# The 64 absolute sums of the down weights, beside gate and up, taken by VectorE instead of ScalarE

### What is the reference?

```python
def _quant_weight(w):
    scale = jnp.clip(jnp.mean(jnp.abs(w)), EPS, None)
    wq = jnp.clip(jnp.round(w / scale), -1.0, 1.0) * scale
    return w + jax.lax.stop_gradient(wq - w)
...
def bitlinear(x, w):
    return jnp.einsum('btc,oc->bto', _quant_act(x), _quant_weight(w))
h = bitlinear(x, w_gate_up)
a, b = jnp.split(h, 2, axis=-1)
h = jax.nn.silu(a) * b
return bitlinear(h, w_down)
```

### What does the change do?

The 64 sums leave ScalarE's program. VectorE takes each instead with one reduction over the tile, with absolute values, placed in the period after its second ternary tile and ahead of its wait for Silu and of hst. The buffer that took ScalarE's unused elementwise output goes away. The loads, their order, their two buffers and their semaphores stay as they are.

```diff
     wd_s = [_sb(ph8, nc, f"wds{i}", [128, 2048]) for i in range(NDS)]
-    wd_dump = _sb(ph8, nc, "wd_dump", [128, 2048], BF16)
     wgu_i = _sb(ph8, nc, "wgu_i", [128, 2048], I32)
...
                 a.activation(g_st[f % 2][:], h_st[f % NHS][:], AF.Abs).then_inc(s_abs, 1)
-                for k in down_tiles(f):
-                    a.wait_ge(s_wds[k % NDS], 16 * (k // NDS + 1))
-                    if k:
-                        a.wait_ge(s_wda, k)
-                    a.activation(wd_dump[:], wd_s[k % NDS][:], AF.Abs,
-                                 accum_out=ppcol[:, 128 + k:129 + k]).then_inc(s_wda, 1)
...
                 if f + 2 < NF:
                     ternary(2 * f + 5)
+                for k in down_tiles(f):
+                    v.wait_ge(s_wds[k % NDS], 16 * (k // NDS + 1))
+                    v.reduce_sum(ppcol[:, 128 + k:129 + k], wd_s[k % NDS][:], axis=AX.X,
+                                 apply_absolute_value=True).then_inc(s_wda, 1)
                 v.wait_ge(s_silu, f + 1)
                 v.wait_ge(s_ub, f + 1)
```

### What does the profiler show before the change?

One profiled execution on the slowest core, in us unless ns is written; L12 is line 12 of the kernel. 1 busy time (PEld: TensorE's weight loads), 2 busy tenths in 40 slices (PEclk: granted clock), 3 DMA queues, 4 the chain that ended last, 5 costly groups with the idle time before them and its releaser, 6 DMA issues. The chain is left out here.

```text
span 2850.9 us, 29605 instructions; the slowest of 8 cores (2818.9 to 2850.9 us)
## 1 busy us (share of the span) xinstructions
PE 2059.4 (72%) x10796; PEld 1041.1 (37%) x10796; DVE 1420.2 (50%) x1501; ACT 838.6 (29%) x1123; POOL 189.4 (7%) x292
## 2 busy tenths in 40 slices
PE   0126425444441866579899999999999967799997
PEld 0124312344431322234444444444444433244443
DVE  2372128566663001010266666666666657654543
ACT  1354138555551111121133333333321124300000
POOL 0000000000000000000000111111000012220100
PEclk9977657677775888789999999999999989999999
DMA  7524764333345999973288888888865359866552
GB/s 157 184 89 123 162 219 175 122 133 133 133 146 138 200 212 230 213 204 148 98 276 300 294 293 288 290 295 290 291 221 196 131 196 319 304 219 223 190 197 78
DMA packets 89250, 578.05 MB, mean 203 GB/s; under 512 B 10770, under 2 KB 11026, under 8 KB 33682
## 3 DMA queue, kind: packets, MB, share of 16 engines
q1 hardware_dynamic: 49826, 361.17, 36.6%
q0 software_dynamic: 39280, 214.98, 27.6%
HBM read 581.35 MB, written 50.33 MB: 222 GB/s over the span
## 5 line engine op out<-in xcount | busy, mean ns | idle before, releaser
L1250 PE MATMUL pg<-k1r,wgut 128*128 128x512 bf16 x2048 | 453.7, 380 | 0.0
L1250 PE MATMUL pu<-k1r,wgut 128*128 128x512 bf16 x2048 | 452.5, 379 | 0.0
L211 DVE TENSOR_REDUCE ppcol<-pp 128x1 f32<-128x2048 f32 x77 | 174.4, 2282 | 515.2 <-DMA pp<-wgu 515.2
L1051 PE MATMUL pw<-wob,wgb 128*128 128x512 bf16 x1024 | 249.3, 409 | 148.9 <-DMA wob<-wo 85.9
L1427 PE MATMUL pd<-k,wdt 128*128 128x512 bf16 x1536 | 337.0, 383 | 11.8 <-DVE hq L1501 6.8
L1250 PEld LDWEIGHTS pg<-k1r,wgut 128*128 128x128 bf16 x2048 | 200.9, 98 | 242.1 <-issue 1.6
L1250 PEld LDWEIGHTS pu<-k1r,wgut 128*128 128x128 bf16 x2048 | 200.2, 98 | 241.8
L1266 ACT ACTIVATE gst<-hst 128x1024 f32<-128x1024 f32 x64 | 67.6, 1057 | 578.3 <-DVE hst L1322 578.3
L1427 PEld LDWEIGHTS pd<-k,wdt 128*128 128x128 bf16 x1536 | 151.3, 99 | 197.4 <-issue 19.7
L1051 PEld LDWEIGHTS pw<-wob,wgb 128*128 128x128 bf16 x1024 | 105.1, 104 | 292.9 <-issue 190.5
L218 ACT ACTIVATE pp_dump<-pp 128x2048 bf16<-128x2048 f32 x51 | 97.5, 1912 | 352.0 <-DMA pp<-wgu 352.0
(11 more groups left out here) (205 smaller groups left out, 2142.8 us busy)
## 6 DMA issues: line engine op xcount, KB each, us to landing
pp<-wgu SPq DMA_DIRECT2D x128, 1024.0 KB, 6.2
wguf<-wgu SPq DMA_DIRECT2D x128, 1024.0 KB, 8.2
wds<-wd POOLq DMA_DIRECT2D x64, 1024.0 KB, 9.4
wdf<-wd SPq DMA_DIRECT2D x64, 1024.0 KB, 7.5
wob<-wo POOLq DMA_DIRECT2D x16, 2048.0 KB, 21.3
h_spill<-hst POOLq DMA_DIRECT2D x64, 512.0 KB, 4.9
hq<-h_spill POOLq DMA_DIRECT2D x64, 512.0 KB, 6.9
xt<-x_tm SPq DMA_DIRECT2D x16, 1024.0 KB, 5.9
```

Source lines behind the costliest of these rows:

```text
L211: v.reduce_sum(ppcol[:, tile:tile + 1], pp_buf[tile % NPP][:], axis=AX.X, apply_absolute_value=True).then_inc(s_ppv, 1)
L1051: mm = t.matmul(pw[k % 8][:], wg_b[gr % 2][:, 512 * i + 128 * ft: 512 * i + 128 * (ft + 1)], wo_b[un % 2][:, 512 * i:512 * (i + 1)], start ...
L1250: mm = t.matmul(bank[:, 512 * th:512 * (th + 1)], wgu_t[k % NWT][:, 128 * c:128 * (c + 1)], k1r3[:, c, 512 * th:512 * (th + 1)], start=c = ...
```

### How fast was the old version?

| what | value |
| --- | --- |
| time, median of 3 runs | 2846.79 us (2843.59 to 2847.76) |
| the profiled execution, its own time | 2852.48 us |
| its span on the slowest core (core 1) | 2850.9 us; the 8 cores 2818.9 to 2850.9 us |
| busy over the whole span | TensorE (PE) 72%, VectorE (DVE) 50%, ScalarE (ACT) 29%, GpSimd (POOL) 7% |
| busy from 1600 to 1700 us, inside gate and up | PE 100.00 us, DVE 68.94 us, ACT 34.87 us, POOL 10.89 us |
| granted TensorE clock there, DMA | 1.00 of full speed; DMA engines 0.86 busy, 291 GB/s |
| gate and up | from about 1413 to 2303 us; the sums of wds from 1434.6 to 2087.8 us |

### What happened to the run time?

New time over old: 1.0315, so slower.

The changed kernel takes 2936.33 us (median of 3 runs) against 2846.79 us before: ratio 1.0315, 95% interval 1.029 to 1.034, so it is about 90 us slower. The profiled execution has a span of 2933.6 us on its slowest core, here core 0; the other seven cores lie between 2904.8 and 2930.6 us.

The account below looks back on a forecast made before the run. TensorE was taken to bound gate and up at 13.82 us a period; three periods of perhaps 42.2 us against 41.5 added at most 12 us of lag, swallowed by 16.8 us of run-ahead: 2849 us, range 2838 to 2886.

Parts of the forecast that it names:

- VectorE's 146 us of added work: Gate and up, VectorE: 64 reductions of 2.28 us over 48 periods, 9.13 us per three periods against 11.7 us idle.
- the load was the danger: Gate and up: GpSimd issues tiles of f+1 after hst of f; hst of f+1 stands behind the reduction; landing 7.9 to 10.8 us.
- run ahead by about 16.8 us: TensorE, gate and up: four weight tiles and two banks each were estimated to allow 16.8 us of lag before it stalls.
- the price of the loop: From hst through load and sum to next hst: 13.0 us one tile, 15.7 us two, three periods about 41.7 to 42.2 us.
- the load's time from issue to landing: Down tile loads in the loop: 8.4 us for a single tile, 10.6 us for the second of two.
- The 0.7 us of lag: Gate and up: three periods at perhaps 42.2 us against TensorE's 41.5; at most 0.7 us each time, 12 us over 16 times.
- The 17 us of slack: TensorE's run-ahead by buffers, estimated at 16.8 us; in the slower case 17 us of 56 us lost would be hidden.
- The prediction's own other case: Loads land 1 us later: each three periods lose about 3.5 us, 56 in all, 17 hidden; about 2886 us; slower 0.37.
- the single tile's price: Loop in a one-tile period: about 2.3 + 8.4 + 2.3 = 13.0 us, against TensorE's period of 13.82 us.
- the two-tile price: Loop in a two-tile period, the second tile landing last: 2.8 + 10.6 + 2.3 = 15.7 us.

### Why was the prediction wrong?

The prediction was 2849 us, no change, and the kernel took 2936 us.

The main cause of the loss is a loop of waits that the change closed. GpSimd issues the down tiles of a period only behind hst of the period before; with the sum on VectorE and ahead of hst, the next hst waits for that load. The loop took 14.06 us in periods with one tile and 19.63 us in those with two, against TensorE's 13.82 us, and VectorE was idle 148.3 us for tiles. Breaking the loop at either end, with every added reduction kept, brought the time of the kernel before back: with the loads issued ahead of the wait for hst the ratio to it was 0.9999 (0.9989 to 1.001), and with the sums taken behind hst the kernel took 2854.6 us beside 2854.9 us (a single run).

Point by point:

- That VectorE's 146 us of added work would fit into its idle time was right: the reductions took 2.29 us each, and with the loads issued ahead they cost nothing.
- That the load was the danger, and the loop its form, was right. That TensorE could run ahead by about 16.8 us before it stalls was right too: hst of period 47 came 103.2 us later than before, hst of period 63 only 86.5 us, so 16.7 us were hidden and won back in the last 16 periods, which have no sums.
- The step that failed is the price of the loop: 13.0 us with one tile, 15.7 us with two, some 42 us for three periods. It measured 14.06 and 19.63 us, 47.8 us for three. The term that was too small is the load's time from issue to landing. For a single tile 8.4 us was taken, below the median of 9.0 us that the kernel before showed and without a reason; it measured 9.6 us (14.06 us less 2.30 us to the issue and 2.20 us from the sum to hst). For the second tile of a pair an issue at 2.8 us and 10.6 us to landing were taken; they measured 3.7 and 13.8 us (19.63 us less 3.67 and 2.20 us). The 0.7 us of lag expected in each three periods were 6.3 us, and over 16 times that is 100 us instead of 12. The 17 us of slack then hide little. The prediction's own other case, loads 1 us later and 2886 us, had the mechanism and was still too small.
- Why the single tile's price failed: it was taken from loads that GpSimd issued in 0.53 or 0.89 us, while VectorE stood idle for 1.95 us behind hst until TensorE released it. The added reduction, 2.2 us ahead of hst, fills that idle time, so VectorE's ternary instruction moves to the moment of the issue. The issue then takes 1.37 us and ends with that instruction. It is so from the first period of the changed kernel on, before VectorE had waited for any tile, and it stays so (median 1.37, longest 1.42 us); the slow issue comes from the order of the work, and not from a growing lag:

```profile
1429.08 1.21 DVE L1319 TENSOR_TENSOR hst<-ust,sst 128x1024 f32<-128x1024 f32 x1
1430.22 1.22 DVE L1298 TENSOR_TENSOR gst<-pg,r1rep 128x1024 f32<-128x1024 f32 x1
...
1431.35 1.28 DVE L1273 TENSOR_SCALAR wgu_i<-wguf,swcol 128x2048 int32<-128x2048 f32 x1
1431.38 1.36 POOL L1223 DMA_DIRECT2D wds<-wd  x1
```

  With the two issues of GpSimd merely swapped, the tile ahead of the 512 KB store, the tile was issued 0.47 us sooner and in 0.53 us, the single tile's period fell to 12.13 us (VectorE's own work is 11.92 us), and the ratio to the kernel before was 1.0000 (0.9974 to 1.0027). With tiles and store issued by ScalarE in the old order the period was 12.09 us, so the store ahead does not cost this by itself. How the 2 us divide between the later start, the longer issue and the store's bytes was not measured singly.
- Why the two-tile price failed: part is the same slow issue, twice in a row (2.77 us for both). The rest looks like traffic, but this is argued and not shown: no run changed the traffic alone. The store, two down tiles and two gate and up tiles (4.5 MB) are issued within 7 us. The DMA view of the changed kernel from 1688 to 1700 us, around the pair issued at 1688.79, in 40 equal slices (busy tenths, then GB/s):

```profile
DMA  0100499970008099976997999999999999999999
GB/s 0 55 0 0 191 396 396 382 300 27 27 27 137 0 246 246 191 191 191 300 355 300 410 382 410 437 437 410 410 410 410 437 437 410 437 382 410 437 410 437
```

  After a short burst (1689.2 to 1690.7 us, probably the store) the DMA engines are mostly idle until 1692.2 us, just behind the end of the two issues at 1691.56; from there they are busy throughout, and about 400 GB/s are held only from some 6 us after the first issue. The 10.6 us that the prediction gave the second tile came from loads spread over the period; here it took 14.0 us. Where ScalarE issued the tiles, or GpSimd ahead of the store, two-tile periods still took 17.3 to 18.2 us.
- Periods of two tiles are not the whole cause: with one tile in each of the 64 periods the kernel was still 1.0133 times as long, at 14.50 us a period.
- TensorE's lower clock (granted 0.93 of full between 1600 and 1700 us, where it was 1.00 before, with a tile of 32 matmuls at 9.69 us behind a wait of 3.7 us instead of 7.07 us) is taken as a consequence: TensorE had waited for a ternary tile before it, and VectorE waited for TensorE only three times, 5.5 us, so a faster tile would have ended in a longer wait.

On the slow issue the Trainium skill, "SBUF — State Buffer", section "SBUF: two separate sides", says that GpSimd cannot write the descriptors of its DMAs while VectorE runs an instruction in a two-port mode, so that the DMA engines stand idle, and advises issuing from ScalarE or SyncE. The trace agrees with that rule in the times of the issue: on GpSimd 1.37 us beside the ternary instructions (float32 to int32, int32 to bfloat16) and 0.53 us beside the reductions or an idle VectorE, and 0.34 us when ScalarE issued the tile ahead of the store. That this lock is the mechanism is the page's account; the runs show the times.

### What carries over to other kernels?

When work moves to another engine, ask what it now waits for and what stands behind it there: a sum that was free to be late on ScalarE became, ahead of hst on VectorE, a link in a loop through a load. Price such a loop in the state that the change makes, with the idle moments filled by the added work, not by durations from rows in which those moments existed, and take no duration below the median of its rows without a reason. Where a loop comes near the period (13.0 us forecast against 13.82), look for the cheap way to break it: here issuing the load before the wait, taking the sum after hst, or issuing the load ahead of the store each gave back the loss of 3%, as far as the runs can tell (the second of them is a single run).

### What did the runs show of the hardware?

GpSimd's issue of a 1 MB load took 0.53 us alone. In the kernel before it took 0.89 to 0.90 us where it began half a microsecond into a VectorE ternary instruction:

```profile
1671.49 1.28 DVE L1280 TENSOR_SCALAR wgu_i<-wguf,swcol 128x2048 int32<-128x2048 f32 x1
...
1671.99 0.90 POOL L1224 DMA_DIRECT2D wds<-wd  x1 [2.51 <-ACT wd_dump L1271]
```

In the changed kernel, where both started together, it took 1.37 us. In either case it ended 0.12 us after that instruction (1672.89 against 1672.77, and 1710.09 against 1709.97). Beside a VectorE reduction, or a product that reads PSUM, it stayed at 0.53 us. The order of two issues on GpSimd, which moved a tile's issue forward by half a microsecond and shortened it by 0.84 us, was worth 3% of the time (ratios to the kernel before of 1.0315 and 1.0000).
